# K and Q projections in the two alternating PSUM banks of a transformer decoder layer

### Which function is being tuned?

```python
def _L0_xattn_ref(query_input, key_input, value_input, W_Q, W_K, W_V, W_O, b_Q, b_K, b_V, b_O):
    q = jnp.einsum('bpm,hmd->bphd', fp8_round(query_input), fp8_round(W_Q)) + b_Q
    k = jnp.einsum('bpm,hmd->bphd', fp8_round(key_input), fp8_round(W_K)) + b_K
    v = jnp.einsum('bpm,hmd->bphd', fp8_round(value_input), fp8_round(W_V)) + b_V
    scores = jnp.einsum('bqhd,bkhd->bhqk', q, k) / attn_scale
    scores = jnp.where(causal[None, None], scores, jnp.float32(IGNORE))
    pattern = jax.nn.softmax(scores, axis=-1)
    z = jnp.einsum('bkhd,bhqk->bqhd', v, pattern)
    return jnp.einsum('bqhd,hdm->bqm', z, W_O) + b_O
```

### What was edited?

K and Q get numbers among the side products, so they alternate between banks 7 and 3 with the rest. The semaphores for their bank (`p_kq`, `d_l`) are gone; L902 now signals the read of its bank as the others do. K no longer waits for `z_rest`, nor Q for K's L902, nor `weighted` for Q's L902. Each side product now waits for the read of the product two before it in a sequence that has K and Q in it. The tables' places are unchanged. The order in a middle round is: V 1, K 3, wo0 3, wo1 4, Q 6, wo2 6, wo3 8, V 9, K 11, kv0 12, kv1 13, Q 14, x2T0 15, V 17, x2T1 18, K 19, kv2 19, kv3 20, gate 21, Q 22, q0 23, V 25, q1 26, K 27, vTk 28, Q 30, vTkWp 31, V 33, K 35, Q 38, y0 38, y1 39, V 41, K 43, Q 46, V 49, x1T0 51, K 52, x1T1 53, Q 54, V 57, K 59, Q 62.

```diff
     def number(self, job, k=0):
-        return self.base + [(j, n) for _, j, n in self.table if j not in "KQ"].index((job, k))
+        return self.base + [(j, n) for _, j, n in self.table].index((job, k))
...
+BEHIND_V = 1 + sum(n >= 57 and job in "KQ" for n, job, _ in TABLE_NEXT)
...
             def proj_k(r, p):
+                B7 = PS[:, bank_of(r.number("K", p)), :]
...
-                    last = mm(B6, wK[:, k, p * P:(p + 1) * P], cq_s[:, k, :], start=k == 0, stop=k == DC - 1)
+                    last = mm(B7, wK[:, k, p * P:(p + 1) * P], cq_s[:, k, :], start=k == 0, stop=k == DC - 1)
...
             def product(r, job, k):
-                if job in ("K", "Q"):
-
-                    wait_past(pe, d_z, r.i, PAIRS, k - 2 + (PAIRS if k < 2 else 0))
-                    wait_past(pe, d_l, r.i, 2 * PAIRS, kq_events(job, k) - 1)
-                    (proj_k if job == "K" else proj_q)(r, k).then_inc(p_kq, 1)
-                    return
                 if r.number(job, k) > 1:
                     wait_read(pe, r.number(job, k) - 2)
                 if job == "V":
                     last = proj_v(r, k)
+                elif job == "K":
+                    last = proj_k(r, k)
+                elif job == "Q":
+                    last = proj_q(r, k)
...
             def scores(r, u):
                 if u % (2 * TT) == 0:
-                    pe.wait_ge(d_l, at(r.i, 2 * PAIRS, 2 * p + 2))
+                    wait_read(pe, r.base - 1 if p == 1 else r.number("Q", p % PAIRS))
...
             def weighted(r, p):
                 if p >= 1:
                     wait_read(pe, r.number("V", p))
+                elif r.own:
+                    wait_read(pe, r.base - BEHIND_V)
                 else:
-                    wait_read(pe, r.base - 2)
                     wait_read(pe, r.base - 1)
                 wait_past(pe, d_z, r.i, PAIRS, p)
-                pe.wait_ge(d_l, at(r.i, 2 * PAIRS, 2 * p + 6 if r.ahead else min(2 * p + 6, 2 * PAIRS) if r.own else 0))
...
             # VectorE, job K or Q
-                    V.scalar_tensor_tensor(low[:, k % 2, :], B6, bias[:, k:k + 1], high[:, k % 2, :].bitcast(F32),
-                                           ALU.add, ALU.subtract).then_inc(d_l, 1)
+                    V.scalar_tensor_tensor(low[:, k % 2, :], PS[:, bank_of(r.number(job, k)), :], bias[:, k:k + 1],
+                                           high[:, k % 2, :].bitcast(F32), ALU.add, ALU.subtract).then_inc(x7[r.number(job, k) % 2], 1)
```

More of the change, by code:

```diff
@@ L119, in number, with products_of @@
     def number(self, job, k=0):
-        return self.base + [(j, n) for _, j, n in self.table if j not in "KQ"].index((job, k))
+        return self.base + [(j, n) for _, j, n in self.table].index((job, k))
     def slot(self, u):
         return [(job, k) for s, job, k in self.table if s == u]
[L127 to L132, removed]
+def products_of(table):
+    return len(table)
+PER_ROUND = products_of(TABLE_OWN + TABLE_TAIL + TABLE_NEXT)
+BEFORE_0 = products_of(TABLE_NEXT) - products_of(TABLE_TAIL)
 def kq_events(job, k):
@@ L144, in first_round @@
 def first_round():
-    return Round(0, in_bank7(TABLE_NEXT), 1, tail=False)
+    return Round(0, products_of(TABLE_NEXT), 1, tail=False)
 def middle_round(i):
@@ L156, in epilogue @@
 def epilogue():
-    return Round(NB, NB * PER_ROUND - in_bank7(TABLE_TAIL), 2 * NB - 1, own=False, ahead=False)
+    return Round(NB, NB * PER_ROUND - products_of(TABLE_TAIL), 2 * NB - 1, own=False, ahead=False)
 PRODUCTS = NB * PER_ROUND
+BEHIND_V = 1 + sum(n >= 57 and job in "KQ" for n, job, _ in TABLE_NEXT)
 PRODUCT_BANKS = (7, 3)
@@ L310, in decoder_kernel @@
         d_z = sem("Z_rest")
-        p_kq, a_h, d_l = sem("KQ_mm"), sem("KQ_rounded"), sem("KQ_rest")
+        a_h = sem("KQ_rounded")
         p_s, p_t, p_z = sem("score_mm"), sem("probT_mm"), sem("z_mm")
@@ L462, in _ @@
             mm = nc.tensor.matmul
-            B6 = PS[:, 6, :]
             def q_features(r, m):
@@ L519, in proj_k @@
                 for k in range(DC):
-                    last = mm(B6, wK[:, k, p * P:(p + 1) * P], cq_s[:, k, :], start=k == 0, stop=k == DC - 1)
+                    last = mm(B7, wK[:, k, p * P:(p + 1) * P], cq_s[:, k, :], start=k == 0, stop=k == DC - 1)
                 return last
             def proj_q(r, p):
+                B7 = PS[:, bank_of(r.number("Q", p)), :]
                 if p == 0:
@@ L526, in proj_q @@
                 for k in range(DC):
-                    last = mm(B6, wQ[:, k, p * P:(p + 1) * P], x1qT_s[:, k, :], start=k == 0, stop=k == DC - 1)
+                    last = mm(B7, wQ[:, k, p * P:(p + 1) * P], x1qT_s[:, k, :], start=k == 0, stop=k == DC - 1)
                 return last
@@ L764, in read @@
                     high, bias = (KH, bK_c) if job == "K" else (QH, nbQ)
-                    act.wait_ge(p_kq, at(r.i, 2 * PAIRS, kq_events(job, k)))
-                    A(high[:, k % 2, :], B6, ACT.Identity, bias=bias[:, k:k + 1]).then_inc(a_h, 1)
+                    act.wait_ge(p7, r.number(job, k) + 1)
+                    A(high[:, k % 2, :], PS[:, bank_of(r.number(job, k)), :], ACT.Identity, bias=bias[:, k:k + 1]).then_inc(a_h, 1)
                     return
```

### What does the profiler show before the change?

How to read it: one execution, slowest core, us unless ns; L and a number is a source line. 1 busy time by engine, 2 the same in 40 slices (tenths; PEclk the granted TensorE clock), 3 DMA queues, 4 the chain that set the end, 5 groups by cost and what they waited for, 6 DMA issues and landing times.

```text
span 1502.6 us, 27935 instructions
## 1 busy us (share of the span) xinstructions
PE 1295.6 (86%) x8082; PEld 858.6 (57%) x8159; DVE 1049.4 (70%) x3195; ACT 671.8 (45%) x1771; POOL 678.0 (45%) x933
## 2 busy tenths in 40 slices
PE   4489899899899899899899898842999999999980
PEld 2266576576576576576576565442566665666650
DVE  5778767767767767767767767687566666666656
ACT  1166656656656656656656656522112112121210
POOL 2135425425425424524534524305466666666654
PEclk9689999999999999999999999965999999999995
DMA  4300000000000001001001000463132222322327
GB/s 158 99 2 15 29 29 15 29 29 15 29 30 15 29 9 35 29 2 43 29 1 43 2 1 30 163 230 120 36 49 45 46 48 43 49 43 48 47 41 227
DMA packets 58268, 74.46 MB, mean 50 GB/s; under 512 B 9104, under 2 KB 45456, under 8 KB 57776
## 3 DMA queue, kind: packets, MB, share of 16 engines
q1 hardware_dynamic: 42096, 54.21, 10.7%
q0 software_dynamic: 16064, 18.93, 7.8%
HBM read 51.06 MB, written 22.05 MB: 49 GB/s over the span
## 4 chain that ended last, share of the span: by engine, by line
PE 65%; DVE 17%; ACT 8%; issue 7%; DMA 2%; POOL 1%; SPq 0%; DVEq 0%; POOLq 0%; ACTq 0%
PE PS L700 16%; PE PS L633 10%; PE PS L723 7%; PE PS L617 7%; PE PS L544 6%; ACT arena L790 5%; PE PS L607 4%; DVE arena L987 3%; PE PS L534 2%; ACT w3L L766 2%; PE PS L479 2%; PE PS L714 2%; PE PS L505 2%; PE PS L471 2%; DVE w3H L996 1%
## 5 line engine op out<-in xcount | busy, mean ns | idle before, releaser
L1371 POOL TENSOR_SCALAR arena<-arena 128x512 f32<-128x512 f32 (+3 forms) x512 | 277.3, 546 | 414.4 <-DVE arena L992 411.1
L790 ACT ACTIVATE arena<-arena 128x512 f32<-128x512 f32 (+3 forms) x512 | 285.4, 558 | 158.4 <-DVE arena L987 154.3
L700 PE MATMUL PS<-arena 128*128 x572 | 271.3, 597 | 0.7 <-DVE arena L1240 0.7
L987 DVE CUSTOM_DVE_ANT_0 arena<-PS,cst 128x512 f32<-128x512 f32 (+3 forms) x512 | 243.6, 476 | 9.9 <-PE PS L607 9.8
L617 PE MATMUL PS<-cst,arena 128*128 128x128 f32 x1280 | 224.7, 288 | 19.1 <-ACT arena L809 10.5
L607 PE MATMUL PS<-w3L 64*128 64x512 f32 (+3 forms) x1536 | 190.2, 353 | 12.5 <-DVE arena L987 12.1
L617 PEld LDWEIGHTS PS<-cst,arena 128*128 128x128 f32 x1280 | 142.2, 143 | 101.1 <-issue 47.1
L871 ACT ACTIVATE hTH<-PS 128x512 fp32r<-128x512 f32 x71 | 42.4, 597 | 323.8 <-PE PS L714 323.8
L1410 POOL DMA_INDIRECT sum_rows<-arena,scatter_l x71 | 114.7, 1616 | 116.3 <-DVE arena L1264 110.1
L633 PE MATMUL PS<-arena 128*64 128x512 f32 (+3 forms) x1024 | 154.8, 443 | 8.9 <-DVE w3L L902 8.1
L809 ACT ACTIVATE arena<-PS 128x512 f32<-128x512 f32 (+3 forms) x256 | 110.2, 430 | 112.6 <-PE PS L617 112.6
(11 more groups left out here) (158 smaller groups left out, 2146.9 us busy)
## 6 DMA issues: line engine op xcount, KB each, us to landing
arena<-in_xT SPq DMA_DIRECT2D x8, 512.0 KB, 3.7
arena<-in_cT SPq DMA_DIRECT2D x8, 512.0 KB, 4.7
arena<-in_x SPq DMA_DIRECT2D x8, 512.0 KB, 3.9
x_rows<-arena SPq DMA_DIRECT2D x8, 512.0 KB, 3.0
sum_rows<-arena SPq DMA_DIRECT2D x8, 512.0 KB, 4.1
arena<-in_W3T SPq DMA_DIRECT2D x1, 4096.0 KB, 15.4
arena<-in_W1T SPq DMA_DIRECT2D x4, 1024.0 KB, 18.7
arena<-in_b SPq DMA_DIRECT2D x2, 2048.0 KB, 10.8
```

The costliest lines, as they stand in the source:

```text
L700: last = mm(PS[:, bank + h, :], xgT[:, h, k * P:(k + 1) * P], w_e[:, k * FF:(k + 1) * FF], start=k == 0, stop=k == DC - 1)
L790: A(prob[:, b, 0:n], prob[:, b, 0:n], ACT.Exp, bias=smin[:, b:b + 1], scale=-1.0, accum_out=ssum[:, b:b + 1]).then_inc(a_e, 1)
L987: V.tensor_tensor_reduce(prob[:, b, 0:n], PS[:, score_bank(r, u), 0:n], cst[:, C_MASK + SEQ - n:C_MASK + SEQ], 1.0, 3.0 * FAR, ALU.add, AL ...
L1371: G.tensor_scalar(prob[:, b, 0:n], prob[:, b, 0:n], sinv[:, b:b + 1], 1.0, ALU.mult, ALU.mult).then_inc(g_n, 1)
```

### How long did it take before?

| | |
|---|---|
| time, median of 3 | 1507.19 us (1507.16 to 1508.12) |
| profiled execution: time, span | 1504.39 us, 1502.6 us |
| TensorE matmul busy | 1295.6 us, 86% |
| VectorE busy | 1049.4 us, 70% |
| ScalarE busy | 671.8 us, 45% |
| GpSimd busy | 678.0 us, 45% |
| granted TensorE clock, mean | 0.949 of full speed |
| 100 to 920 us (attention): TensorE, VectorE busy | 759.67 us, 602.41 us |

### What was expected?

The prediction took attention to be bound by TensorE, nearly always busy in a fixed order. From 1507.2 us it took 11 us of freed waits and added 24 us of new waits: 1520 us, 8 times in 10 between 1506 and 1533 us.

### Did it help?

Slower: a run takes 2.0% more time than it did.

| | before | after |
|---|---|---|
| time, median (4 runs each) | 1507.18 us (1505.4 to 1508.12) | 1536.85 us (1536.23 to 1538.89) |
| ratio after / before, 95% interval | | 1.0201 (1.0183 to 1.0218) |
| profiled execution, span | 1502.6 us | 1534.4 us |
| TensorE matmul busy | 1295.6 us | 1301.6 us |
| VectorE busy | 1049.4 us | 1049.7 us |

The kernel is 29.7 us slower; the two profiled executions differ by 31.8 us. VectorE's work is the same, and what changed is who waits. These are TensorE's waits in the changed kernel (engine, line <- releaser: us in total, times, longest); its lines stand at most one off those of before: L504 is y, L545 wo, L478 kv, L606 the scores, L632 `weighted`, L901 the second read of K and Q.

What follows compares the result with a forecast made beforehand.

Steps and rivals of the forecast that it cites:

- the kv term: At kv1, kv2 and kv3, new waits behind K, ScalarE's x2T read and K: 0.3 to 0.4 us each, 1.0 us a round.
- the absorption of a quarter to a third: Later waits on VectorE and ScalarE should absorb that share of the new waits' 34 us, leaving about 24 us.
- a wait removed from K gains almost nothing: K's wait for the subtraction is mostly shadowed by the row minimum; gain chiefly ahead of wo0, 0.35 us in 7 rounds, 2.5 us.
- the weighted sums give back up to 8.1 us: `weighted` no longer waits for VectorE's second read of Q, which gives back up to 8.1 us.
- the second y product comes 2.2 us later: y1 must wait for VectorE's second read of Q, ending at 374.98 against y1's old start at 372.77: 2.2 us.
- the output projections lose 0.8 us twice: wo1 waits for K's second read, 0.8 us; wo3 waits likewise for Q's, an estimated like 0.8 us.

### Why the prediction had the right sign and was too small

The prediction was 1520 us, with a range of 1506 to 1533 us; the kernel took 1536.85 us. The main cause of the loss is new waits of TensorE, 6.1 us a round in the changed kernel. Since K and Q were put into the sequence of products that alternate between two banks, the product two behind a K or Q waits until VectorE has made its second read of it, and that read stands last in VectorE's unit; the third kv product (kv2) waits for ScalarE's read of the product x2T in the same way. With only those waits added to the old kernel, banks unchanged, it took 1557.7 us against 1506.0 us. With K and Q in the two banks and these waits taken away by order, all but a part at kv (VectorE's second reads earlier in three units, the first y product and the second x2T product one unit earlier) it took 1493.9 us. Below, a stretch is the time between the starts of two V products; TensorE's order in it is the same before and after.

The steps of the prediction that failed are the kv term, put at 1.0 us a round and measured at 2.40 us, and the absorption of a quarter to a third, which was nothing.

- **That a wait removed from K gains almost nothing, 0.35 us a round.** Right in its mechanism. The profile of before put 13.9 us down to it, but the score matmuls behind K are released by a row minimum that VectorE makes after the same subtraction. When K came earlier, their wait for it grew from 12.1 to 21.5 us. In the middle rounds it gained only ahead of the output projection: with the wait put back that stretch grew by 0.38 us a round, and one stretch of the first round by 0.55 us, some 3 us in all. The kernel took 8 us more, 1545.2 us; the rest goes with stretches in which the clock fell.
- **That the weighted sums give back up to 8.1 us.** About right: a round gained 0.97 us in its last three stretches, some 7 us, and the last round 2.0 us. Putting that wait back took 1.2 us a round and 2.3 us in the last, some 10 us; the kernel took 1553.0 us, 16 us more, of which 3 us go with the clock and 1.3 us lie in the first round.
- **That the second y product comes 2.2 us later.** Right, and the best read of the terms: the stretch grew from 13.69 to 15.91 us. It was read by setting the end of VectorE's second read (374.98 us) against the start of the product that would come to wait for it (372.77 us).
- **That the output projections lose 0.8 us twice.** Right, though the second was an estimate by likeness: their starts moved by 0.80 and 0.94 us. The stretch grew by 1.83 us with the waits alone, and by 1.49 us in the changed kernel, where K comes earlier.
- **That the kv products lose 1.0 us a round.** This step failed in size: 2.40 us. The wait of the second kv product, kv1, did not show (its stretch is 14.37 us before, 14.38 us after). The third kv product, kv2, put at 0.3 to 0.4 us, starts 1.57 us after K instead of 0.22 us, 1.35 us later, because it now waits for ScalarE's read of the x2T product (1.19 us of idle time). That read has to wait its turn: x2T's matmuls end at 344.20 us, but in ScalarE's order an exponential stands first, which waits 0.50 us for a row minimum, so the read starts only at 345.31 us. kv3 comes 0.85 us later. These three were guessed together, where the timelines of before had the answer by the rule used for y: the x2T read ended 1.30 us after kv2's start (338.38 against 337.08 us), and K's second read 0.80 us after kv3's (340.57 against 339.77 us).
- **That later waits absorb a quarter to a third.** This step failed outright: nothing was absorbed. TensorE was busy for 20.55 of 20.95 us and 16.36 of 16.46 us in two of the stretches hit, which fits that there was little waiting left in them to take the new waits up. With the waits added to the old kernel the stretches behind kept their lengths (14.37 and 14.39 us; 11.30 and 11.30 us).

By stretches the change costs 7 x 1.49 us at the output projections, 6 x 2.40 and once 1.16 us at kv (the first round has no x2T), and 7 x 2.22 us at y, 41.5 us. The last three stretches give back 6.8 us in 7 rounds and the last round 2.0 us. Stretches in which the clock fell add 2.9 us, and the first three stretches of the first round are 3.9 us shorter, in which the clock was low too and which I have not separated. With the two ends of the kernel that is the 31.8 us between the two profiled executions; the medians differ by 29.7 us.

Kv and absorption together make the miss: with 2.40 us for kv in place of 1.0, and no absorption, the prediction's own sum would be 1507 - 11 + 43 = 1539 us. With one of the two mended alone it would be about 1527 or 1530 us.

The advice of the Trainium skill ("Perfetto Trace Analysis", section Matmuls) is that independent matmul groups rotate through different PSUM banks, so that ScalarE's and VectorE's reads of one overlap the next group's matmuls. The trace agrees for K, whose wait for the read of the weighted sums (13.9 us) went away. It also shows the other side of joining a rotation: in two banks each product waits for the slowest reader two places back, here up to 2.10 us.

### What carries over to other kernels?

Before a product joins a shared rotation of buffers, write out the new order and look, for each member, at who reads the buffer two places back and where that read stands in its engine's own order; a read that nobody waited for may stand last at no cost, until someone does. Price each new wait by the end of that read against the start of the product, and count it in full where TensorE is busy without a gap. A wait that the profile puts down to one releaser is worth removing only if the next instruction's own releaser comes earlier: here 13.9 us of idle time was worth some 3 us.

### What did the runs show of the hardware?

- The idle time ahead of a matmul group understates a stop. The second output projection's row showed 0.57 us, and its start moved by 0.80 us; the two stops of kv showed 1.88 us (1.19 and 0.69), their starts moved by 2.20 us (1.35 and 0.85), and the stretch grew by 2.40 us. Matmuls that ran into each other before the change start apart after it, so starts, or stretches between fixed points, give the price.
- TensorE's granted clock fell now and then in attention to half of full speed, in no fixed round, but in the middle rounds always in the stretch with y or in the one behind it (a stretch lies between the starts of two V products). With the wait of the weighted sums put back, a y stretch in which it fell took 17.45 us at a mean clock of 0.90 (0.50 from 390 to 393 us), and the same stretch at 1.00 took 15.89 us: 1.56 us for this fall. There TensorE had stood still for 2.10 us ahead of y1, until 388.62 us. In the kernel before the clock was 0.66 in the mean between 386 and 391 us, and at 386.32 us TensorE had come out of a stop of 0.87 us for a row minimum. The two levels are those named by the Trainium skill ("TensorE: Matmul & The Clock Gate", section What's actually happening): 1.2 and 2.4 GHz, chosen by how busy TensorE has been recently. That stops bring the falls is not shown: the same 2.10 us ahead of y1 stood in four other rounds of that kernel at a clock of 1.00. The profiled executions had two such falls in the seven rounds of the kernel before, three in the changed kernel, six with the waits alone, and four in the fastest kernel, of 1493.9 us. They belong to the spread of the times: the kernel with K's wait put back ranged from 1538.17 to 1546.57 us.
